# Attention and experts in one kernel: half-heads projected once, two heads to a slot, the gate folded into the projections

**Profile.** One profiled execution on the slowest core, in us unless ns is written; L12 is line 12 of the kernel. 1 busy time (PEld: TensorE's weight loads), 2 busy tenths in 40 slices (PEclk: granted clock), 3 DMA queues, 4 the chain that ended last, 5 costly groups with the idle time before them and its releaser, 6 DMA issues. The chain is left out here.

```text
span 1133.8 us, 30113 instructions
## 1 busy us (share of the span) xinstructions
PE 937.4 (83%) x10021; PEld 779.6 (69%) x10144; DVE 781.1 (69%) x1946; ACT 690.0 (61%) x1683; POOL 755.7 (67%) x839
## 2 busy tenths in 40 slices
PE   2579999999999999999999999883289999999300
PEld 1357777777777777777777777662189999999300
DVE  5587999999999999999999999742431111111286
ACT  1256656666666666566666565560377777777376
POOL 5665566776677667766776676335167777778475
PEclk9799999999999999999999999995599999999755
DMA  1554654565456536645654564411752323321465
GB/s 54 130 105 99 127 118 96 127 134 118 95 134 134 110 105 134 130 105 113 136 126 98 123 134 112 90 38 44 212 143 80 85 80 84 83 81 57 118 180 173
DMA packets 141315, 125.89 MB, mean 111 GB/s; under 512 B 13312, under 2 KB 109840, under 8 KB 141168
## 3 DMA queue, kind: packets, MB, share of 16 engines
q1 hardware_dynamic: 130064, 102.84, 39.5%
q0 software_dynamic: 8640, 17.97, 5.3%
q10 hardware_dynamic: 2464, 3.18, 1.0%
HBM read 32.23 MB, written 24.31 MB: 50 GB/s over the span
## 5 line engine op out<-in xcount | busy, mean ns | idle before, releaser
L542 ACT ACTIVATE p<-ps_exp 128x512 f32<-128x512 f32 x384 | 230.5, 602 | 189.6 <-PE ps_exp L984 123.2
L674 DVE TENSOR_REDUCE row_max<-ps_max 128x2 f32<-128x512 f32 x256 | 175.0, 684 | 31.8 <-PE ps_max L961 28.3
L398 POOL TENSOR_TENSOR rope_sum<-rope_cos,rope_sin 128x512 f32<-128x512 f32 x128 | 164.1, 1282 | 10.6 <-DVE rope_sin L718 10.4
L1289 POOL DMA_INDIRECT y_dram<-ys,xs x142 | 138.6, 976 | 47.7 <-issue 42.7
L1450 DVE TENSOR_TENSOR ys<-ps_y,b_sb 128x256 f32<-128x256 f32 x71 | 30.1, 424 | 196.9 <-PE ps_y L1523 195.8
L446 POOL DMA_INDIRECT xs_dram<-x,row_no x128 | 129.1, 1008 | 32.7 <-issue 31.8
L1523 PE MATMUL ps_y<-w_sb,hid 128*128 x1136 | 139.9, 277 | 3.4 <-DMA w_sb<-w 2.4
L1523 PEld LDWEIGHTS ps_y<-w_sb,hid 128*128 128x128 f32 x1136 | 133.7, 194 | 4.8 <-issue 4.0
L412 POOL TENSOR_TENSOR parts<-rope_sum,parts 128x512 f16<-128x512 f32 x64 | 74.4, 1163 | 71.0 <-ACT parts L485 71.0
L1344 ACT ACTIVATE hid<-ps_h,b_sb 128x256 f32<-128x256 f32 x284 | 111.4, 475 | 13.5 <-PE ps_h L1512 13.4
L860 PE MATMUL ps_rope<-xT,w_rope 128*128 128x256 f16 x768 | 98.4, 280 | 12.9 <-DVE rope_cos L718 12.9
(11 more groups left out here) (192 smaller groups left out, 2395.3 us busy)
## 6 DMA issues: line engine op xcount, KB each, us to landing
k_stack<-parts SPq DMA_DIRECT2D x96, 256.0 KB
q_stack<-parts SPq DMA_DIRECT2D x96, 256.0 KB
xs<-xs_dram SPq DMA_DIRECT2D x71, 132.0 KB, 2.3
y<-y_dram SPq DMA_DIRECT2D x32, 256.0 KB, 3.3
k_stack<-parts SPq DMA_DIRECT2D x96, 64.0 KB
q_stack<-parts SPq DMA_DIRECT2D x96, 64.0 KB
x_in<-x SPq DMA_DIRECT2D x32, 128.0 KB, 6.7
x_res<-x SPq DMA_DIRECT2D x32, 128.0 KB, 6.5
```

What stands on the lines that cost most here:

```text
L398: g.tensor_tensor(rope_sum[:, s], rope_cos[:, s], rope_sin[:, s], ALU.add).then_inc(sum_done, 1)
L542: a.activation(dst, ps_exp[:, u % 2], ACT.Exp, scale=SCALE).then_inc(exp_done, 1)
L674: v.tensor_reduce(row_max[:, 1, h:h + 2], ps_max[:, u % 2].rearrange("p (h t) -> p h t", h=2), AX.X, ALU.max).then_inc(max_done, 1)
L1289: g.indirect_dma_start(out=y_dram, out_offset=bass.IndirectOffsetOnAxis(ap=xs[:, b.slot, r, C:C + 1].bitcast(I32), axis=0), in_=ys[:, b.sl ...
```

**Starting point.**

| what | value |
|---|---|
| time, median of 3 runs | 1137.81 us (1135.59 to 1138.52) |
| profiled execution, its time / its span | 1135.81 us / 1133.8 us |
| TensorE / VectorE / ScalarE / GpSimd busy, whole span | 83% / 69% / 61% / 67% |
| attention, 100 us from 300 us on: ScalarE busy | 63.96 us |
| in the same 100 us, VectorE: one `above` / `no_less` / `no_less` times `earlier` / maximum of both / `rank` | 1082 / 279 / 280 / 417 / 277 ns |
| in the same 100 us, TensorE: `oT` with `ident` (36 columns) / `x1` transposed / logits, busy in all | 9.4 / 1.7 / 2.0 us |
| steps of attention, DMA: engines' share in the same 100 us | 0.52 |
| experts' tiles, 850 to 1000 us: TensorE busy | 150.00 of 150 us |
| last stage from 1060 us on: share of the chain in `y<-y_dram` loads | 22.5% |

**Computes.**

```python
# x: 32 sequences x 256 tokens x 128; 16 heads, content 8 + rope 32 per head
kv_c = rmsnorm(x @ W_kv) * g_kv;  q_c = x @ W_q
k = concat(heads(kv_c @ W_kdec), rope(heads(x @ W_krope)))
q = concat(heads(q_c @ W_qdec), rope(heads(q_c @ W_qrope)))
v = heads(kv_c @ W_vdec)
# rope(a): halves a1, a2 -> (a1 cos - a2 sin, a2 cos + a1 sin)
x = layernorm(x + softmax(causal(q @ k.T * scale)) @ v @ W_o)
logits = x @ gate_w.T                      # 8 experts
top_w, top_i = top_k(softmax(logits), 2);  top_w /= top_w.sum() + 1e-9
y[e] = gelu(x @ w1[e] + b1[e]) @ w2[e] + b2[e]
out = layernorm(x + sum_k top_w[k] * y[top_i[k]])
```

**Change tried.**

- Rope: the weights' two halves are projected once each; cosine and sine of both are taken from the same two products, and sums become a difference and a sum. Half of the projections are left. The parts hold a half-head in 16 x 8 rows, so each part is stacked by two DMAs of half the size.
- V: two heads share a 32-row slot of the products, with 9 rows each, so the output `oT` has two blocks of 256 columns for four.
- Gate: the centred gate weights are appended to the first projection and, multiplied by W_o, to the output projection; their sum gives the logits but for the factor `rstd1`, which is applied later. The transposed rows and the logits product go.
- Ranking: VectorE's eight-largest and its index search take the place of pairwise comparisons. Ranking ends a step earlier, and the scatter moves from four steps behind to three.
- The negated row maxima move from VectorE to ScalarE, with two buffers for the maxima.
- Rows are kept once: `x_in` serves the residual too, `x1_all` is written directly and scattered from. A token's two result rows lie side by side in DRAM and are loaded by one DMA.

```diff
                 def stack(b, side, tile, at, part):
-                    rope = parts[:, b.par, side, part, 0:NG].rearrange("p g t -> p (g t)")
-                    rows_at = slice(3 * DC + at, 3 * DC + 3 * DR, 3)
-                    sp.dma_start(tile[rows_at, b.slot].rearrange("p (j g) t -> p j (g t)", j=4),
-                                 rope).then_inc(stacked[b.slot], 16)
+                    for half in range(2):
+                        first = 3 * DC + 3 * (DR // 2) * half + at
+                        sp.dma_start(tile[first:first + 3 * (DR // 2) - 2:3, b.slot].rearrange("p (j g) t -> p j (g t)", j=8),
+                                     parts[:, b.par, side, part, 2 * half:2 * half + 2].rearrange("p g t -> p (g t)")
+                                     ).then_inc(stacked[b.slot], 16)
                     first = DC * at
                     sp.dma_start(tile[first:first + DC, b.slot], parts[:, b.par, side, part, NG]).then_inc(stacked[b.slot], 16)
...
-                def neg_max_of(b):
-                    v.tensor_scalar(neg_max[:, :, :].rearrange("p r h -> p (r h)"),
...
+                def neg_max_of(b):
+                    act.wait_ge(max_done, b.idx * UNITS + UNITS)
+                    wait(act, neg_maxT_ready, b.idx)
+                    a.activation(neg_max[:, :, :].rearrange("p r h -> p (r h)"),
...
                 def resid_of(b):
+                    out = ps_out[:, 0:RB * (C + E)].rearrange("p (r c) -> p r c", r=RB)
+                    v.tensor_tensor(resid[:, :, :], out[:, :, 0:C], x_in[:, b.idx % XIN], ALU.add).then_inc(resid_made, 1)
+                    wait(dve, ranked, RANKING * b.idx - 2)
+                    v.tensor_tensor(score[:, :, :], out[:, :, C:C + E], x_gate[:, b.idx * RB:b.idx * RB + RB, :],
+                                    ALU.add).then_inc(raw_read, 1)
...
+                def top_logits(b):
+                    dve.wait_ge(raw_read, b.idx + 1)
+                    for r in range(RB):
+                        v.max(sorted_logits[:, bass.ds(b.idx * RB + r, 1), :].rearrange("p a e -> p (a e)"),
+                              score[:, r]).then_inc(ranked, 1)
...
-                def rope(b, n):
-                    side = n // 2
+                def rope(b, side):
                     if side:
                         pe.wait_ge(splitT_copied, b.idx + 1)
-                    for sw, read, done in ((0, cos_done, rope_a), (1, sin_done, rope_b)):
-                        wait(pe, read, 4 * b.idx + n)
-                        for k in range(2):
-                            g = 2 * (n % 2) + k
-                            hi, lo = (w_rope[:, side, sw, m, g] for m in range(2))
+                    wait(pe, cos_done, 4 * b.idx + 2 * side)
+                    wait(pe, sin_done, 4 * b.idx + 2 * side)
+                    for half, done in ((0, rope_a), (1, rope_b)):
+                        for g in range(2):
+                            hi, lo = (w_rope[:, side, half, m, g] for m in range(2))
...
-                        for dst, first in ((y0, 0), (y1, N)):
-                            sp.dma_start(dst[:, b.slot], tiles_at(y_dram[first:first + N], b.idx * GT, GT)
-                                         ).then_inc(comb_in[b.slot], 16)
+                        sp.dma_start(y01[:, b.slot].rearrange("p n k c -> p n (k c)"),
+                                     y_dram[bass.ds(b.idx * (2 * GT * P), 2 * GT * P)].rearrange(
+                                         "(n p k) c -> p n (k c)", p=P, k=2)).then_inc(comb_in[b.slot], 16)
```

More of the change, by code:

```diff
@@ L29 @@
 UNITS = 12
-STACK = 12 * 16
-NWEIGHTS = 14
+STACK = 18 * 16
+NWEIGHTS = 10
 NCONSTS = 22
@@ L39 @@
 ROWLEN = C + 4
-RANKING = 9
+XIN = 8
+RANKING = 6
+READS = 5
 PLACING = 5
@@ L110, in run_all, with attention @@
         step(lambda d: Batch(t + d, (t + d) // ring, (t + d) % ring, (t + d) % 2) if 0 <= t + d < nb else None)
-def attention(nc, logits, ranks, next_row, x1_all, x, weights, tables, xs_dram, scratch):
+def attention(nc, sorted_logits, rstd1, next_row, x1_all, x, weights, tables, xs_dram, scratch):
     NB = x.shape[0]
@@ L218, in attention @@
         dve_step = sem("dve_step")
-        x_loaded = ring_sems("x_loaded")
-        res_loaded = ring_sems("res_loaded")
+        x_loaded = [sem(f"x_loaded{i}") for i in range(XIN)]
         x_hi_made = sem("x_hi_made")
@@ L269, in attention @@
         x1_made = sem("x1_made")
[L270 to L276, removed]
+        raw_read = sem("raw_read")
+        gate_mean_ready = sem("gate_mean_ready")
+        gate_centred = sem("gate_centred")
+        woT_ready = sem("woT_ready")
+        woT_copied = sem("woT_copied")
+        wo_gate_ready = sem("wo_gate_ready")
+        expert_kept = sem("expert_kept")
         ranked = sem("ranked")
@@ L318, in step @@
                     if b := at(4):
[L320 to L324, removed]
+                        wait(sp, resid_made, b.idx - XIN + 1)
+                        sp.dma_start(x_in[:, b.idx % XIN], rows(b)(x)).then_inc(x_loaded[b.idx % XIN], 16)
                     if b := at(0):
@@ L341, in step @@
                             stack(b, 1, q_stack, at_, part)
[L342 to L347, removed]
+                run_all(NB, step, -3, 4, RING)
             @block.gpsimd
@@ L475, in step @@
                         rope_sum_of(b, 3)
-                run_all(NB, step, -4, 4, RING)
+                run_all(NB, step, -3, 4, RING)
                 for s in range(RING):
@@ L542, in exp, with oT_copy @@
                     a.activation(dst, ps_exp[:, u % 2], ACT.Exp, scale=SCALE).then_inc(exp_done, 1)
[L544 to L548, removed]
+                def oT_copy(b):
+                    act.wait_ge(pv_done, b.idx * 2 + 2)
+                    wait(act, o_ready, b.idx)
+                    copy(oT[:, :, :].rearrange("p g t -> p (g t)"), ps_out[:, :]).then_inc(oT_copied, 1)
                 def onT_copy(b):
@@ L552, in onT_copy @@
                     copy(onT[:, :], ps_out[:, 0:T]).then_inc(onT_copied, 1)
[L554 to L569, removed]
+                def neg_max_of(b):
+                    act.wait_ge(max_done, b.idx * UNITS + UNITS)
+                    wait(act, neg_maxT_ready, b.idx)
+                    a.activation(neg_max[:, :, :].rearrange("p r h -> p (r h)"),
+                                 row_max[:, b.par].rearrange("p r h -> p (r h)"), ACT.Copy,
+                                 scale=-1.0 / MSCALE).then_inc(neg_max_made, 1)
                 def step(at):
                     for s in range(UNITS):
-                        if s == 4 and (b := at(-1)):
-                            oT_copy(b, 0)
+                        if s == 0 and (b := at(0)):
+                            neg_max_of(b)
                         if s == 11 and (b := at(-1)):
                             onT_copy(b)
-                        if s == 6 and (b := at(-2)):
-                            x1T_copy(b)
                         if s == 6 and (b := at(3)):
                             c_hi_of(b)
-                        if s == 7 and (b := at(-2)):
-                            logits_copy(b)
-                            x1_copy(b)
                         if s == 8 and (b := at(-1)):
-                            oT_copy(b, 1)
+                            oT_copy(b)
                         if b := at(-1 if s < 4 else 0):
@@ L608, in _ @@
                 act.wait_ge(consts_made, NCONSTS)
-                run_all(NB, step, -4, 4, RING)
+                act.wait_ge(woT_ready, 1)
+                copy(woT[:, :], ps_out[:, 0:C]).then_inc(woT_copied, 1)
+                act.wait_ge(wo_gate_ready, 1)
+                copy(tables_sb[:, 2 * T + C:2 * T + C + E], ps_out[:, 0:E]).then_inc(woT_copied, 1)
+                run_all(NB, step, -3, 4, RING)
             @block.vector
@@ L632, in rope_parts @@
                     for side in range(2):
-                        src = raw[:, side].rearrange("p (j g i) -> p g i j", j=4, g=NG)
-                        for sw in range(2):
-                            for half in range(2):
-                                h2 = half ^ sw
-                                yield (*(w_rope[:, side, sw, k].rearrange("p g (i j) -> p g i j", j=4)
-                                         [:, :, 16 * half:16 * half + 16, :] for k in range(m + 1)),
-                                       src[:, :, 16 * h2:16 * h2 + 16, :])
+                        src = raw[:, side].rearrange("p (j g a i) -> p a g i j", j=8, g=2, a=2)
+                        for half in range(2):
+                            yield (*(w_rope[:, side, half, k].rearrange("p g (i j) -> p g i j", j=8)
+                                     for k in range(m + 1)), src[:, half])
                 for hi, src in rope_parts(0):
@@ L665, in _ @@
                     v.tensor_copy(arranged(w_kv_stack[64:128, k], k, False), arranged(w_kv_split[64:128, k, 1], k, True)).then_inc(weights_made, 1)
+                dve.wait_ge(gate_mean_ready, 1)
```

(122 more changed lines are left out.)

215 lines of the change are left out of this document (87 added, 128 removed).

**Estimate beforehand.** The prediction took the attention stage's stacking loop, 19.7 us a batch, as the bound: 2.5 us over some 33 steps, 83 us, plus some 14 us elsewhere, gave 1041 us, 8 times in 10 between 1003 and 1080.

**After the run.** The edit saved 2.3% of the run time.

| what | before | after |
|---|---|---|
| median time, us | 1137.16 | 1111.22 (1109.08 to 1113.39) |
| ratio to before, 95% interval | | 0.9772 (0.9746 to 0.9799) |
| span of the profiled execution, us | 1133.8 | 1110.9 |
| one step of attention, mean of 31, us | 21.93 | 21.47 |
| transfers of the row maxima, first to last, us | 69.0 to 748.8 | 68.2 to 733.9 |

(Medians of four runs each, with those taken beside the changed kernel.) The kernel got faster by 2.3%, 26 us, where some 97 us were forecast. The spans, 22.9 us apart, say where: 0.8 us at the start, 31 x 0.46 = 14 us in the steps of attention, 10.6 us in the drain behind them, which has a step less; the experts' loop is as it was, and the last stage became 2.1 us longer.

What follows compares the result with a forecast made beforehand.

Steps and rivals of the forecast that it cites:

- TensorE saves 4.4 us a batch: Attention stage: halved rope matmuls save 2.5 us of TensorE a batch; output products, transposed rows and separate logits 1.9 us more.
- VectorE falls to near 17 us, since about 1.5 us of small operations return: Attention, per batch: VectorE loses negation, membership test (1241 and 1280 ns) and comparisons (2.3 us); 1.5 us returns, leaving near 17.
- Stacking is the wait that ends last, 19.7 us: 5.4 to the first issue, 18 issues of 0.63 us, about 3 us for landing: Attention: stacking takes 18 DMAs a batch for 12, between an older batch's last exponent product and the next's first score product.
- Some 33 steps of 2.5 us, 83 us: Attention stage: each batch gets 2.5 us shorter, over some 33 steps, 83 us in all.
- 14 us from one drain step less and one load of the two expert rows: Outside the attention steps: one drain step less and a single, longer-run load of expert rows give some 14 us, an estimate.
- The way to a slower kernel, 1 KB pieces as dear as 2 KB ones: Stacking DMAs: equal cost per piece doubles stacking to some 17 us, loop passes 24 us, time near 1190 us; slower: 0.04.

**Why the prediction was wrong.**

The forecast was 1041 us, and 1111.22 us were measured. The main cause: the step of attention went only from 21.93 to 21.47 us, because two loops of about that length stand side by side in the changed kernel. VectorE, on which the work was to shrink, is 96% busy still, since small instructions stand still behind GpSimd: with half of the rotated rows left out of the stacking the step was still 21.03 us, VectorE 97% busy. And the stacking of keys and queries, now in eighteen transfers for twelve, takes as long: with the stalled instructions moved away the step was 21.22 us, and TensorE waited for the stacks in nearly every one. In times: with the stalled instructions moved to where GpSimd doesn't disturb them the kernel took 1107.69 us, with the second half of the rotated rows left out of the stacking 1097.79 us, and with both 1058.3 us, against 1111.22 us.

- *TensorE saves 4.4 us a batch.* Partly right. Rope products went from 24 and 16 a batch to 12 and 8, the 36-column output products from 1.9 us a batch to 1.0. TensorE's busy time went from 20.8 us a step to 18.1 (from 284.66 and 252.41 of 300 us), so 2.7 us are seen; it was not what set the step. The forecast added up rows that overlap: in 100 us of the kernel before, the rows of all TensorE products add up to some 140 us, and TensorE was busy 95.28.
- *VectorE falls to near 17 us, since about 1.5 us of small operations return.* This is the first step that failed; its own terms, 94.84 us in 4.5 batches less 4.8 and 1.5 back, already give 17.8. The removed operations were sized about rightly, 4.8 us (5.5 with four short ones that it didn't name). What came back was 3.9 us of new ones (`pick` 2.12, the cast 0.68, index search 0.45, eight-largest, scores and membership 0.63) and 1.4 us on old ones (the rows 0.87, the query split 0.53), 5.3 us in all. With the stalled instructions moved, VectorE needs 17.3 us a step, so the 17 us are there once these don't stall.
- *Stacking is the wait that ends last, 19.7 us: 5.4 to the first issue, 18 issues of 0.63 us, about 3 us for landing.* The loop is real, and its size was off, which is the second step that failed: from the first issue to the last landing it had 14.3 us, and the 3 us in it for landing stood on no row. With the stalled instructions moved it was 16.1 us in the mean, however long the issuing took (11.7 to 12.9 us), so that the loop is 5.3 + 16.1 = 21.4 us. The bytes set that, 1.92 MB a batch, with the DMA engines up to 94% busy: with the eighteen transfers kept and half of the columns of the rotated rows left out (1.15 MB), the issuing stayed at 12.2 us, the last stack landed 2.5 us behind it where TensorE waited for it, the step was 19.97 us and the kernel took 1067.17 us. Nor does this wait end last alone: in the changed kernel TensorE waited 1.0 us for stacks in 400 us and some 54 for VectorE.
- *Some 33 steps of 2.5 us, 83 us.* With 0.46 us a step it was 14 us.
- *14 us from one drain step less and one load of the two expert rows.* The drain gave 10.6 us. The load gave nothing: one of 512 KB lands in 4.0 us where two of 256 KB took 3.3 each, and the last stage took 76.7 us for 74.6.
- *The way to a slower kernel, 1 KB pieces as dear as 2 KB ones.* It did not come. In the same 100 us the DMA engines moved 107 GB/s at a share of 0.51, before 113 at 0.52. The Trainium skill, "DMA: Bandwidth & Descriptors", section "Why small descriptors are slow (HBM only)", says that transfers within SBUF are spared that penalty; the trace agrees, down to 512 B pieces: with half the columns in each transfer of rotated rows it was 80 GB/s at a share of 0.31.

The trace before had the warning for VectorE: the negation and the membership test, 1.24 and 1.28 us for 32 and 16 elements, were long for their size, and the prediction booked that as their own cost. Each began within a GpSimd instruction and ended 0.04 us after it:

```profile
329.49 1.31 POOL L398 TENSOR_TENSOR rope_sum<-rope_cos,rope_sin 128x512 f32<-128x512 f32 x1
329.60 1.24 DVE L684 TENSOR_SCALAR neg_max<-row_max 128x32 f16<-128x32 f32 x1
...
336.80 1.28 POOL L398 TENSOR_TENSOR rope_sum<-rope_cos,rope_sin 128x512 f32<-128x512 f32 x1
336.84 1.28 DVE L779 TENSOR_SCALAR member<-rank 128x16 f16<-128x16 f32 x1
```

What is not settled: why the kernel with the stalled instructions moved and half of the rotated rows left out of the stacking still takes 19.71 us a step, with TensorE at 90% and VectorE at 87%; and why single issues take 1 to 2 us longer than the others in most steps, with whole stacks as with thin ones. The three kernels with lighter stacking leave work out, so they size the loop; they are no versions of the kernel.

**What to carry to other kernels.**

A small instruction that is long for its shape may be waiting: look at what the neighbouring engine does at that moment before you count its removal as a gain, and before you put new instructions of the kind in the same place. When two loops have nearly the same length, each experiment on one alone says that little is to be won; only both together show what they hold (here 4, 13 and 53 us). And where a loop runs through a DMA queue, size it twice: by its issues with the landing of the last behind them, and by the time from the first issue until all the bytes have landed. The longer of the two counts (here 12.2 + 2.5 us and 16.1 us).

**What the runs showed of the hardware.**

A VectorE instruction that meets GpSimd instructions set back to back can stand through more than one: `pick` came 0.83 us before the end of the first and ended only with the second, 2.12 us for work of 0.19 us. Beside GpSimd's indirect scatters the same instruction ran at full speed, and so did the eight-largest and the reductions from PSUM beside its tensor instructions.

The time to issue followed the number of transfers and not their size: twelve took 8.1 us in the mean in the kernel before (256 and 64 KB each) and 8.0 with half of the rotated rows left out (128 and 64 KB), eighteen 12.3 us with whole rows (128 and 64 KB) and 12.2 with half of their columns (64 KB).
